# Aggregation gathers written out, with their indices read in place

**Trace summary.** One profiled execution on the slowest core, in us unless ns is written; L12 is line 12 of the kernel. 1 busy time (PEld: TensorE's weight loads), 2 busy tenths in 40 slices (PEclk: granted clock), 3 DMA queues, 4 the chain that ended last, 5 costly groups with the idle time before them and its releaser, 6 DMA issues.

```text
span 2556.3 us, 23237 instructions
## 1 busy us (share of the span) xinstructions
PE 1432.4 (56%) x6355; PEld 1022.2 (40%) x6355; DVE 1170.7 (46%) x3143; ACT 349.8 (14%) x531; POOL 1779.5 (70%) x1963
## 2 busy tenths in 40 slices
PE   4432443343445443333686999999957878776000
PEld 3332333333444443333553656565534545443000
DVE  7577576657888884322353221212122121211398
ACT  2100000000000000000241332323222222212000
POOL 1578777777777777777357777777777777777530
PEclk9756665655666665556798999999978989888555
DMA  7221111111212211111133222222222212222665
GB/s 212 61 89 46 47 48 47 48 46 56 54 53 54 60 52 43 49 51 50 43 81 107 51 45 51 51 45 51 45 51 45 51 22 45 51 45 51 198 232 207
DMA packets 144747, 174.50 MB, mean 68 GB/s; under 512 B 61166, under 2 KB 113656, under 8 KB 144563
## 3 DMA queue, kind: packets, MB, share of 16 engines
q0 software_dynamic: 55424, 65.19, 12.0%
q1 hardware_dynamic: 76327, 76.53, 9.5%
q10 hardware_dynamic: 12940, 32.09, 3.7%
HBM read 114.90 MB, written 59.31 MB: 68 GB/s over the span
## 4 chain that ended last, share of the span: by engine, by line
POOL 38%; issue 28%; PE 16%; DVE 13%; DMA 1%; DVEq 1%; SPq 1%; ACT 1%; POOLq 0%; ACTq 0%
POOL big_h L518 29%; PE ps L780 9%; POOL ring L462 7%; DVE big_x L1543 2%; DVE big_t L1129 2%; DVE ring L1056 1%; DVE big_t L1130 1%; PE ps L796 1%; PE ps L842 1%; PE ps L747 1%; PE ps L843 1%; PE ps L859 1%; PE ps L788 1%; DVEq L1061 1%; SPq L321 1%
## 5 line engine op out<-in xcount | busy, mean ns | idle before, releaser
L462 POOL DMA_INDIRECT ring<-hp_tab,g_idx x832 | 841.9, 1012 | 246.0 <-issue 229.0
L518 POOL DMA_INDIRECT big_h<-src_tab,f_idx x800 | 766.6, 958 | 239.7 <-issue 236.2
L780 PE MATMUL ps<-ring 128*128 128x128 f32 x1664 | 382.6, 423 | 707.1 <-issue 512.8
L780 PEld LDWEIGHTS ps<-ring 128*128 128x128 f32 x1664 | 358.3, 327 | 727.2 <-issue 678.1
L897 PE MATMUL ps<-big_t,big_x 128*128 (+1 forms) x896 | 383.2, 585 | 145.7 <-ACT big_x L646 126.1
L909 PE MATMUL ps<-big_x 128*112 128x256 f32 x1792 | 440.2, 389 | 10.6 <-ACT big_x L646 10.6
L1375 DVE TENSOR_TENSOR big_h<-big_h 128x128 f32<-128x128 f32 x25 | 7.3, 292 | 797.4 <-DMA big_h<-src_tab,f_idx 797.4
L909 PEld LDWEIGHTS ps<-big_x 128*112 128x112 f32 x1792 | 304.1, 177 | 104.9 <-issue 21.2
L897 PEld LDWEIGHTS ps<-big_t,big_x 128*128 128x128 f32 x896 | 179.4, 206 | 317.4 <-issue 222.2
L1056 DVE TENSOR_SCALAR ring<-iota_row,g_cols 128x128 f32<-128x128 f32 x832 | 226.5, 365 | 5.4 <-PE ps L747 3.4
L603 ACT ACTIVATE hp_sb<-big_h 128x896 f32 (+1 forms) x7 | 6.7, 954 | 1172.1 <-DVE scrap L1285 1145.7
(11 more groups left out here) (288 smaller groups left out, 1134.3 us busy)
## 6 DMA issues: line engine op xcount, KB each, us to landing
y_tab<-ring ACTq DMA_DIRECT2D x14, 1792.0 KB, 7.6
big_t<-y_tab SPq DMA_DIRECT2D x9, 2048.0 KB, 10.2
ring<-hp_tab,g_idx POOLq DMA_INDIRECT x832
big_h<-src_tab,f_idx POOLq DMA_INDIRECT x800, 2.4
rec_tab<-big_h SPq DMA_DIRECT2D x25, 384.0 KB
big_x<-x SPq DMA_DIRECT2D x7, 896.0 KB, 11.5
x_tab<-big_x SPq DMA_DIRECT2D x7, 896.0 KB
big_x<-x_tab SPq DMA_DIRECT2D x1, 6272.0 KB, 22.4
```

The lines of the kernel that those rows point to most:

```text
L462: pool.indirect_dma_start(out=g_ring[:, s, j, :], out_offset=None, in_=hp_tab, in_offset=bass.IndirectOffsetOnAxis(ap=g_idx[:, h, s * ET + ...
L518: pool.indirect_dma_start(out=rec_in[:, s, j, :], out_offset=None, in_=src_tab, in_offset=bass.IndirectOffsetOnAxis(ap=f_idx[:, s, j:j + 1 ...
L780: mm = nc.tensor.matmul(ps[:, s, 0:P], g_ring[:, s, j, :], oh_ring[:, s, j, :], start=(j == 0), stop=(j == ET - 1))
```

**Old kernel.**

- time, median of 3 (lowest to highest): 2558.38 us (2554.13 to 2559.96)
- the profiled execution, its own time: 2558.08 us
- its span: 2556.3 us
- GpSimd busy: 1779.5 us, 70%
- TensorE matmul busy: 1432.4 us, 56%
- VectorE busy: 1170.7 us, 46%
- ScalarE busy: 349.8 us, 14%

**Computes.**

```python
def _L0_gnn_ref(x, edge_vals, Wp, bp, W1, b1, W2, b2, src, dst):
    h = jax.nn.relu(x @ Wp.T + bp)
    hp = h ** MU                                   # MU = 2.0
    msgs = edge_vals[:, None] * hp[src]            # 106250 x 128
    agg = jax.ops.segment_sum(msgs, dst, num_segments=N)   # N = 6250
    agg = agg ** (1.0 / MU)
    return h @ W1.T + b1 + agg @ W2.T + b2
...
x = x + _L0_gnn_ref(_layernorm(x, axis=-1), edge_weight, ...)
x = x + _L0_ffn_ref(_layernorm(x, axis=-1)[None], ..., L0_ffn_edge_index)[0]
```

**Modification.** The 832 gathers of the aggregation are written out as straight code, group by group, with no hardware loop. Each reads its 128 indices from `srcT` itself, so the 52 copies into `g_idx`, their waits and the spacing operations go. The wait for the ring slot stays. The branch for edges outside their window (not taken with these inputs) keeps its copy, in a smaller `g_idx`.

```diff
@@ -221,7 +221,7 @@
         base_all = sb("base_all", [P, GG])
         far = sb("far", [1, 1], I32)
         far_cols = sb("far_cols", [P, 2, ET])
-        g_idx = sb("g_idx", [P, 2, 2 * ET], I32)
+        g_idx = sb("g_idx", [P, ET], I32)
 
 
         s_src = sb("s_src", [P, FC], I32)
@@ -265,7 +265,7 @@
         rel_rdy, ge_tp, ge_ev = sem("rel_rdy"), sem("ge_tp"), sem("ge_ev")
         far_idx, far_gath, far_oh, far_mm, far_add, agg_done = (sem("far_idx"), sem("far_gath"), sem("far_oh"),
                                                                 sem("far_mm"), sem("far_add"), sem("agg_done"))
-        idx_cp, oh_rdy, mm_done, add_done = sem("idx_cp"), sem("oh_rdy"), sem("mm_done"), sem("add_done")
+        oh_rdy, mm_done, add_done = sem("oh_rdy"), sem("mm_done"), sem("add_done")
         gath = [sem(f"gath{i}") for i in range(2)]
         key_rdy, key_tp = sem("key_rdy"), sem("key_tp")
         key_cp = sem("key_cp")
@@ -446,44 +446,32 @@
                 pool.wait_ge(h_ev, g + 1)
                 pool.tensor_copy(hT[:, bass.ds(g * GN, GN)], h_now).then_inc(hT_cp, 1)
 
-            def gather_pair(p, h, first):
-
-                for s in range(2):
-                    if not first:
-                        pool.wait_ge(mm_done, 2 * p + s - 1)
-                        if s == 1:
-                            apart(pool, 4)
-                    if s == 0:
-                        pool.tensor_copy(g_idx[:, h, :], srcT[:, bass.ds(2 * p, 2), :].rearrange("p a j -> p (a j)")
-                                         ).then_inc(idx_cp, 1)
-                        pool.wait_ge(idx_cp, p + 1)
-                        apart(pool)
-                    for j in range(ET):
-                        pool.indirect_dma_start(out=g_ring[:, s, j, :], out_offset=None, in_=hp_tab,
-                                                in_offset=bass.IndirectOffsetOnAxis(
-                                                    ap=g_idx[:, h, s * ET + j:s * ET + j + 1], axis=0)
-                                                ).then_inc(gath[s], 16)
+            def gather_group(g):
+
+                if g >= 2:
+                    pool.wait_ge(mm_done, g - 1)
+                for j in range(ET):
+                    pool.indirect_dma_start(out=g_ring[:, g % 2, j, :], out_offset=None, in_=hp_tab,
+                                            in_offset=bass.IndirectOffsetOnAxis(ap=srcT[:, g, j:j + 1], axis=0)
+                                            ).then_inc(gath[g % 2], 16)
 
             pool.wait_ge(consts, 1)
             pool.wait_ge(cols_ev, 3)
             pool.wait_ge(ge_ev, 2)
             pool.wait_ge(hp_out, 16 * NG)
-            gather_pair(0, 0, True)
-            with pool.Fori(0, (GG // 2 - 2) // 2) as i:
-                for k in (1, 2):
-                    gather_pair(2 * i + k, k % 2, False)
-            gather_pair(GG // 2 - 1, 1, False)
+            for g in range(GG):
+                gather_group(g)
 
 
             with pool.If(pool.value_load(far[0:1, 0:1], min_val=0, max_val=1) > 0):
                 pool.wait_ge(mm_done, GG)
                 with pool.Fori(0, GG) as g:
-                    pool.tensor_copy(g_idx[:, 0, 0:ET], srcT[:, bass.ds(g, 1), :].rearrange("p a j -> p (a j)")).then_inc(far_idx, 1)
+                    pool.tensor_copy(g_idx[:, :], srcT[:, bass.ds(g, 1), :].rearrange("p a j -> p (a j)")).then_inc(far_idx, 1)
                     pool.wait_ge(far_idx, g + 1)
                     apart(pool)
                     for j in range(ET):
                         pool.indirect_dma_start(out=g_ring[:, 0, j, :], out_offset=None, in_=hp_tab,
-                                                in_offset=bass.IndirectOffsetOnAxis(ap=g_idx[:, 0, j:j + 1], axis=0)
+                                                in_offset=bass.IndirectOffsetOnAxis(ap=g_idx[:, j:j + 1], axis=0)
                                                 ).then_inc(far_gath, 16)
                     pool.wait_ge(far_mm, (g + 1) * NT)
                     apart(pool, 4)
```

**After the run.** Faster: a run takes 1.0% less time than it did.

| | before | changed |
|---|---|---|
| time, median | 2559.17 us (4 runs, 2554.13 to 2562.8) | 2532.05 us (4 runs, 2529.07 to 2535.26) |
| ratio | | 0.9896, 95% interval 0.9873 to 0.9918 |
| the profiled execution, its own time | 2558.08 us | 2529.07 us |
| its span | 2556.3 us | 2527.3 us |

The change saves 27 us, about 1.0%. Timed again beside the experiments it took 2534.32 us against 2559.16 us, ratio 0.99 (0.9881 to 0.9918), which is 25 us.

What follows compares the result with a forecast made beforehand. GpSimd's gather issue was taken to bound the stage. Between 38 us (45.7 us removed, 8 us of gaps returned) and 19 us plus something less at pair boundaries, it took 28 us: 2530 us, 8 times in 10 between 2518 and 2541.

Steps and rivals of the forecast that it cites:

- GpSimd sets the pace of the stage, and TensorE has room.: Gather stage, 93 to 1227 us: GpSimd's busy and idle time fill 1133.6 us; TensorE's batch takes 3.62 us per 10 us group.
- The later stages move up whole.: Stages after the gathers: each waits for the gather stage, so all start earlier by its whole gain.
- Written-out gathers issue as fast as looped ones.: Gather stage: straight code keeps 0.30 us between gathers, as the 49 written-out gathers at the program's end do.
- the feared dearer gap: Gather stage: written-out gathers cost more to fetch, each gap growing 0.06 us, giving about 2580 us; slower had chance 0.06.
- Removed: 45.7 us. Given back: 8 us of gaps.: GpSimd's gather stage: 45.7 us of copies and spacing operations go, gaps grow from 246.0 to about 254 us, 38 us left.
- The undisturbed boundary: 0.37 us saved at a pair's start, something less in its middle.: Between gather groups: 1.61 us becomes 1.24 us at 52 pair starts, 19 us, and something less at 51 other boundaries.
- Its 28 us: Whole kernel: the gain the prediction settled on, 28 us, for a forecast time of 2530 us.
- the 38 us of the other sum: Gather stage: 45.7 us of removed copies and spacing operations less 8 us of returning gaps leave 38 us.
- What lengthened the copies and spacing operations may lengthen gathers instead.: Gather stage: copies and spacing operations ran longer than their undisturbed 0.2 us; the same cause may stretch gathers; no size given.

**Why the prediction was right, and which term was off.**

The main cause is that GpSimd sets the pace of this stage, a chain of gathers that wait for nothing else, and that the change takes work out of the chain: 52 index copies, each with its wait, and 103 spacing operations. With only the loop written out and all of these kept, the kernel took 2558.89 us against 2559.16 us, ratio 1.0 (0.9991 to 1.001), so the loop was no part of the cost. With the copies gone and one spacing operation kept per group it took 2543.8 us; the changed kernel, with both gone, took 2534.32 us beside it. So about 15 us belong to the copies with their waits, 0.3 us for each of 52 pairs, and about 10 us to the spacing operations. The 15 us are a difference of two kernels that also differ in where the gathers read their indices, and no run separates the two. The traces show no cost or gain of the place: a gather behind another one, with nothing beside it, takes 0.94 us with a gap of 0.305 us before it in both kernels.

*GpSimd sets the pace of the stage, and TensorE has room.* Right. From the start of the first gather to the end of the last 1132.9 us passed before, and 1108.1 and 1110.2 us in two profiles of the changed kernel, so the stage gave 23 to 25 us of the 25 and 27 measured. *The later stages move up whole.* Right within their spread: from the last gather to the end 1329.4 us passed before, 1325.7 and 1330.7 us after. In the first profile of the changed kernel the span is 29.0 us shorter, but 3.6 us of that lie in this later stretch and did not come again. TensorE and VectorE did the same work at the faster rate.

*Written-out gathers issue as fast as looped ones.* Right. The 721 gaps between two gathers of one group, without seven long ones, took 219.9 us before and 219.8 us after, 0.305 us each, and the feared dearer gap did not come.

*Removed: 45.7 us. Given back: 8 us of gaps.* The removed part was right, the term given back was mis-sized: it measured 19.9 us (246.0 to 265.9 us of gaps). The prediction took the gaps of the changed kernel as 832 of 0.30 us, 254 us. They were 824 ordinary ones, at boundaries between groups and inside them, 251.2 us, and seven long ones of 14.7 us, so the whole difference of 12 us is the long gaps. These were in the trace before as well: its 246.0 us were 219.9 us of ordinary gaps, 10.8 us in the seven long ones and only about 15 us before the first gathers of the groups. An average over a group of instructions hid three kinds of gap. With 19.9 us instead of 8 this sum gives 45.7 - 19.9 = 26 us, and not 38.

*The undisturbed boundary: 0.37 us saved at a pair's start, something less in its middle.* Right: from the end of one group's last gather to the end of the next one's first the median fell from 1.62 us at pair starts and 1.36 us in the middle of pairs to 1.25 us, 0.37 and 0.11 us less, which is about 24 us in all. The prediction gave no such total. Its 28 us were taken between this floor and the 38 us of the other sum, by judgement and not by a sum of their own. The traces fill in the parts: 24 us, and 9 us more because copies and spacing operations had run longer than undisturbed, less 5.4 us in longer gathers and 3.9 us in long gaps. That the 28 us came so near the 27 and 25 measured owes something to luck, as the long gaps were not in them.

*What lengthened the copies and spacing operations may lengthen gathers instead.* Right, for about half. In the kernel before, these operations ran 9.2 us over their undisturbed 0.20 us. In the changed one the 728 gathers that are not first in a group are 5.4 us longer (733.7 to 739.1). Time over the undisturbed duration (0.94 us for a gather behind another one, 0.98 to 0.99 us for one behind a small operation, 0.20 us for a small operation), gathers and small operations together, was 64 us before, 60 and 62 us after in the two profiles, and 59 to 67 us in the kernels with the loop alone written out and with one or three spacing operations per group: it depends little on what GpSimd has to do. It comes with VectorE's work: of the 207 gathers of the changed kernel with no VectorE operation beside them none took over 0.96 us. Four VectorE operations and one gather of that kernel show how:

```profile
438.19 0.68 DVE L1117 TENSOR_TENSOR big_t<-big_t 128x512 f32<-128x512 f32 x1
438.69 1.60 POOL L454 DMA_INDIRECT ring<-hp_tab,g_cols  x1 [0.30 <-issue]
...
438.79 0.68 DVE L1118 TENSOR_TENSOR big_t<-big_t 128x512 f32<-128x512 f32 x1
439.50 0.69 DVE L1117 TENSOR_TENSOR big_t<-big_t 128x512 f32<-128x512 f32 x1
440.11 0.69 DVE L1118 TENSOR_TENSOR big_t<-big_t 128x512 f32<-128x512 f32 x1
```

and of the kernel before, a longer VectorE operation that leaves the gathers alone:

```profile
643.48 0.94 POOL L462 DMA_INDIRECT ring<-hp_tab,g_idx  x1 [0.30 <-issue]
644.23 2.28 DVE L1158 TENSOR_TENSOR big_t<-ps,big_t 128x2048 bf16<-128x2048 f32 x1
644.73 0.94 POOL L462 DMA_INDIRECT ring<-hp_tab,g_idx  x1 [0.30 <-issue]
```

The first kind reads both its inputs from SBUF, the second one of them from PSUM. Of the gathers of the changed kernel that ran beside one kind of VectorE operation only, the 45 beside the sort's TENSOR_TENSOR of 128x256, both inputs in SBUF, all took over 1.0 us, 1.31 us in the mean; of the 58 beside the 2.28 us TENSOR_TENSOR with an input in PSUM none did, at 0.94 us, nor did the 9 beside a float32 TENSOR_TENSOR that adds PSUM to SBUF. This sorts the gathers of one trace; no run took the VectorE operations away. The Trainium skill, page "SBUF — State Buffer", section "SBUF: two separate sides", says that VectorE and GpSimd share one pair of ports, taken whole for an instruction by a VectorE operation with two SBUF inputs when GpSimd's reads SBUF; by that rule, the traces agree.

*Long gaps were not in the prediction.* Seven times, ahead of the gathers 114, 226 and so on up to 786, GpSimd pauses longer than the ordinary 0.305 us inside a group, and the pause grew from about 1.7 to 2.1 us (the first of them from 0.59 to 1.99 us). In the kernel before:

```profile
567.75 0.21 POOL L457 COPY g_idx<-g_cols 128x16 int32 x1
568.04 0.19 POOL L302 TENSOR_TENSOR scrap<-ones 128x1 f32<-128x1 f32 x1
568.37 0.99 POOL L462 DMA_INDIRECT ring<-hp_tab,g_idx  x1
571.10 0.94 POOL L462 DMA_INDIRECT ring<-hp_tab,g_idx  x1 [1.73 <-issue]
```

and in the changed one:

```profile
557.00 0.94 POOL L454 DMA_INDIRECT ring<-hp_tab,g_cols  x1 [0.31 <-issue]
...
560.12 0.95 POOL L454 DMA_INDIRECT ring<-hp_tab,g_cols  x1 [2.18 <-issue]
```

The time from the end of the group's last gather (the 112th, 224th, ...) to the start of the second one of the next group is nearly the same in all six profiles, 3.25 to 3.50 us, whether there was a copy and a spacing operation in it, three spacing operations, or nothing. So at these seven boundaries the removed operations had run beside something that takes its time anyway, and removing them saved nothing there: 3.9 us returned. The long gap came at the same gathers whatever number of instructions stood between them, so it goes by gathers (or what they move) and not by instructions; what GpSimd does in it is not shown.

**What to carry to other kernels.**

Where an engine issues without waiting, each small operation between two issues costs its duration less what it fills of the gap that is there anyway (here 0.1 us for a 0.20 us operation that fills part of a 0.30 us gap, 0.3 us for a copy with its wait); price it from start to start of the neighbours, not from its busy time. Before an idle sum is spread evenly over a group's instructions, look at its parts: here 12 us of the sum of 38 us hung on it. And a loop's form can move the shares of the chain that ended last without moving the time (the gathers had 7% of it in the loop and 33% written out, at the same time), so the sum of busy and idle time in one engine's window is the safer sign of what bounds a stage.

**What the runs showed of the hardware that was not expected.**

- A long gap comes after every 112 gathers of 128 rows of 512 bytes, in looped and in written-out code alike; from the end of the 112th gather to the start of the 114th about 3.4 us pass. The 800 gathers of 96-byte rows later in the program come in chunks of 32, and of the 775 gaps inside the chunks none is over 0.31 us. Why is open.
- Three independent GpSimd operations on one column took 0.48 us in a row, one alone 0.20 us, so each further one costs 0.14 us.
- The gather right after a small operation took 0.98 to 1.00 us, one after another gather 0.94 us.
